# Vision tower: the first images loaded and embedded in two halves of their patch depth

## The edit

The first 32 images are loaded in two parts, pixel rows 0 to 7 and 8 to 15 of every patch, and the embedding weights in two parts (three blocks of 128 rows each) between them, all on SyncE's queue. The first four groups are packed, transposed and embedded as eight half groups: four upper halves, then four lower ones, each pair adding up in a bank of its own. The second images go on as four whole groups, so that there are 12 turns. Most small loads move from ScalarE's queue to the end of SyncE's. TensorE's warm-up waits for one constant alone and has 32 matmuls instead of 36. On VectorE the first packs stand ahead of the constants, `weight_scales` stands ahead of `embedded(1)`, and the packs of the second images come later.

```diff
+        TURNS = [(j, h) for h in range(2) for j in range(4)] + [(j, None) for j in range(4, 8)]
+        def space_free(n):
+            return (0, 0, 0, 0, 1, 2, 3, 4, 6, 8, 9, 10)[n]
...
@@ SyncE
-            load_images(0)
+            for i in range(2):
+                sp.dma_start(area_a[:, i * HW:(i + 1) * HW], xr[0][:, i * HW:(i + 1) * HW]).then_inc(x_in[i], 16)
+                sp.dma_start(tokw_sb[:, i * KH:(i + 1) * KH, :], tokw_rows[:, i * KH:(i + 1) * KH, :]).then_inc(tokw_in[i], 16)
             sp.dma_start(w_row[0:HALF, 0:6, :], ...)
             sp.dma_start(w_row[0:HALF, 6:8, :], ...)
-            load_images(1)
+            sp.dma_start(area_a[:, 2 * HW:4 * HW], xr[1]).then_inc(x_in[2], 16)
+            (then bs, ws, b_qkv, b_proj)
@@ TensorE
+            pe.wait_ge(consts, 1)
+            warm(32)
+            pe.wait_ge(consts, CONSTS)
...
+            def embed(n):
+                j, h = TURNS[n]
+                pe.wait_ge(xt_ready, n + 1)
+                if n in (0, 4):
+                    pe.wait_ge(tokw_in[n // 4], 16)
+                if j >= 4:
+                    pe.wait_ge(embed_done, (1, 2, 5, 6)[j - 4])
+                bank = 4 + (j if j < 4 else j % 2)
...
             turn_patches(0)
+            for n in range(8):
+                turn_patches(n + 1)
+                embed(n)
+            turn_patches(9)
             turn_normalised(0)            # now also waits for embed_done 4
+            embed(8)
+            turn_patches(10)
+            embed(9)
             turn_normalised(1)
             turn_normalised(2)
+            turn_patches(11)
+            embed(10)
             turn_weights(0)
             turn_weights(1)
+            embed(11)
@@ VectorE
             def embedded(j):
-                v.wait_ge(embed_psum, j + 1)
+                v.wait_ge(embed_psum, j + 5)
...
+            for n in range(0, 8, 2):
+                pack(n)
             v.wait_ge(consts, CONSTS)
...
-            pack(0)
-            pack(2)
             v.wait_ge(w_in, 32)
             mark(v.tensor_reduce(w_max[h96], wr, AX.X, ALU.max))
             v.wait_ge(tokb_in, 16)
             embedded(0)
             then(v.tensor_reduce(w_min[h96], wr, AX.X, ALU.min))
-            pack(4)
+            weight_scales()
             embedded(1)
-            v.wait_ge(small_in, 16 * 3)
+            embedded(2)
+            v.wait_ge(cls_in, 16)
             then(v.bn_stats(bn[:, NT - 1, :], pay[:, NT - 1, 0:C]))
             part_variance(0)
-            weight_scales()
-            embedded(2)
-            pack(6)
+            pack(8)
+            embedded(3)
+            pack(10)
             part_rows(0)
-            embedded(3)
@@ ScalarE
             pack(1)
             pack(3)
+            for n in range(4):
+                patches_out(n)
             pack(5)
             patches_out(4)
             pack(7)
+            for n in range(5, 8):
+                patches_out(n)
             round_weights(range(0, 2))
+            pack(9)
+            patches_out(8)
+            pack(11)
             round_weights(range(2, 5))
+            patches_out(9)
+            round_weights(range(5, 8))
```

More of the change, by code:

```diff
@@ L112, in vit_tower @@
         x_c = part(area_c, 0, [8, PATCH * SEG])
+        KH = KC // 2
+        x_h = [part(area_a, RA + 512 * i, [KH, 128]) for i in range(4)]
         x_t = [part(area_a, RA + 1024 * i, [KC, 128]) for i in range(2)]
@@ L235, in bank_b @@
             return ps[:, b, :].bitcast(BF16)
-        x_in = [sem(f"x_in{i}") for i in range(2)]
-        w_in, tokw_in, tokb_in, small_in, w1_in, w2_in, b1_in, b2_in = (sem(n) for n in ("w_in", "tokw_in", "tokb_in", "small_in", "w1_in", "w2_in", "b1_in", "b2_in"))
+        x_in, tokw_in = ([sem(f"{n}{i}") for i in range(k)] for n, k in (("x_in", 3), ("tokw_in", 2)))
+        cls_in = sem("cls_in")
+        w_in, tokb_in, small_in, w1_in, w2_in, b1_in, b2_in = (sem(n) for n in ("w_in", "tokb_in", "small_in", "w1_in", "w2_in", "b1_in", "b2_in"))
         consts = sem("consts")
@@ L297, in av_bank, with packed_part, images_of @@
             return b // (B // 2) * 4 + 2 * g + b % (B // 2) // AVI
+        TURNS = [(j, h) for h in range(2) for j in range(4)] + [(j, None) for j in range(4, 8)]
+        def space_free(n):
+            return (0, 0, 0, 0, 1, 2, 3, 4, 6, 8, 9, 10)[n]
+        def packed_part(n):
+            j, h = TURNS[n]
+            rows_of = slice(0, PATCH) if h is None else slice(h * PATCH // 2, (h + 1) * PATCH // 2)
+            return (x_c[:, j, :].rearrange("p (r s) -> p r s", s=SEG)[:, rows_of, :],
+                    x_sb[:, j // SIDE, rows_of, j % SIDE, :])
+        def images_of(n):
+            return n // 4
         GH = 4
@@ L302, in vit_tower @@
         W_TBANK = 6
-        V_PACKS, A_PACKS = (0, 2, 4, 6), (1, 3, 5, 7)
+        V_PACKS, A_PACKS = range(0, 12, 2), range(1, 12, 2)
         X_TW, QW = 2 * 1024, B * R
@@ L361, in _ @@
             xr = x.rearrange("(t b) (h r) w c -> t (b h) (r w c)", t=2, r=PATCH)
-            def load_images(t):
-                sp.dma_start(area_a[:, t * PATCH * IMG * CH:(t + 1) * PATCH * IMG * CH], xr[t]).then_inc(x_in[t], 16)
-            load_images(0)
+            tokw_rows = tok_w.rearrange("(c p) d -> p c d", p=128)
+            HW = PATCH // 2 * IMG * CH
+            for i in range(2):
+                sp.dma_start(area_a[:, i * HW:(i + 1) * HW], xr[0][:, i * HW:(i + 1) * HW]).then_inc(x_in[i], 16)
+                sp.dma_start(tokw_sb[:, i * KH:(i + 1) * KH, :], tokw_rows[:, i * KH:(i + 1) * KH, :]).then_inc(tokw_in[i], 16)
             sp.dma_start(w_row[0:HALF, 0:6, :], w_qkv.rearrange("(c p) d -> p c d", p=HALF)).then_inc(w_in, 16)
             sp.dma_start(w_row[0:HALF, 6:8, :], w_proj.rearrange("(c p) d -> p c d", p=HALF)).then_inc(w_in, 16)
-            load_images(1)
+            sp.dma_start(area_a[:, 2 * HW:4 * HW], xr[1]).then_inc(x_in[2], 16)
+            sp.dma_start(bs_row[:, :], bs.partition_broadcast(128)).then_inc(small_in, 16)
+            sp.dma_start(ws_sb[:, :, :], ws.rearrange("(k p) e -> p k e", p=HALF)).then_inc(small_in, 16)
+            sp.dma_start(bq_col[0:HALF, 0:6], b_qkv.rearrange("(c p) -> p c", p=HALF),
+                         allow_slow_non_contiguous=True).then_inc(bq_in, 16)
+            sp.dma_start(bq_col[0:HALF, 6:8], b_proj.rearrange("(c p) -> p c", p=HALF),
+                         allow_slow_non_contiguous=True).then_inc(bq_in, 16)
+            for t in range(3):
+                sp.wait_ge(x_in[t], 16)
             for t in range(2):
-                sp.wait_ge(x_in[t], 16)
-            sp.wait_ge(tokw_in, 16)
+                sp.wait_ge(tokw_in[t], 16)
             sp.wait_ge(w_in, 32)
@@ L399, in _ @@
             mark, _ = tally(consts)
+            mark(pool.memset(ones_b[:, :], 1.0))
             mark(pool.memset(ident[:, :], 0.0))
@@ L403, in _ @@
             mark(pool.memset(tri[:, :], 1.0))
-            mark(pool.memset(ones_b[:, :], 1.0))
             mark(pool.memset(magic_c, MAGIC))
@@ L438, in _ @@
             zeros = [X_TW + i * (QW - X_TW) // 4 for i in range(5)]
-            for i in range(3):
+            for i in range(4):
+                if i % 2 == 0:
+                    pool.wait_ge(packed_v, 2 + i)
                 zero_queries(zeros[i], zeros[i + 1])
-            pool.wait_ge(xt_psum, 2)
-            zero_queries(zeros[3], zeros[4])
             def rstd_of(i):
@@ L465, in _ @@
                 pool.tensor_tensor(token_part(2, i), as_parts(residue[i], i), token_part(1, i), ALU.subtract).then_inc(lo2_done, 1)
-            pool.wait_ge(embed_psum, 8)
+            pool.wait_ge(embed_psum, 12)
             zero_queries(0, X_TW)
@@ L506, in _ @@
         def _(pe):
-            pe.wait_ge(consts, CONSTS)
             def warm(n, bank=WARM_BANK):
@@ L512, in warm @@
                     pe.matmul(ps[:, bank, 0:128], ones_b[:, :], ones_b[:, :], start=True, stop=True)
-            warm(36)
+            pe.wait_ge(consts, 1)
+            warm(32)
+            pe.wait_ge(consts, CONSTS)
             def turn_weights(k):
@@ L522, in turn_weights @@
                 mm.then_inc(w_t_psum, 1)
-            def turn_patches(j):
-                if j in V_PACKS:
-                    pe.wait_ge(packed_v, V_PACKS.index(j) + 1)
-                else:
[L528 to L533, removed]
-                mm.then_inc(xt_psum, 1)
@@ L536, in embed, with turn_patches @@
[L536 to L544, removed]
+            def turn_patches(n):
+                j, h = TURNS[n]
+                if n in V_PACKS:
+                    pe.wait_ge(packed_v, V_PACKS.index(n) + 1)
+                else:
+                    pe.wait_ge(packed_a, A_PACKS.index(n) + 1)
+                if space_free(n):
+                    pe.wait_ge(xt_ready, space_free(n))
+                for k in range(KC) if h is None else range(KH):
+                    bank, at = (2 * (n % 2) + k // 4, k % 4) if h is None else (n % 4, k)
+                    k += (h or 0) * KH
```

(68 more changed lines are left out.)

## The computation

```python
# x: 64 images 64x64x3; patches of 16x16x3 = 768 values; 16 patches per image; width 192
x = x.reshape(B, hp, p, wp, p, C).transpose(0, 1, 3, 2, 4, 5).reshape(B, hp * wp, 768)
h = einsum('bnd,de->bne', x, W) + b                       # 1024 patches x 768 x 192
h = concatenate([cls_tok for every image, h], axis=1)      # 17 tokens
h = h + attention(layernorm(h))      # fake-quantised: global max and min of y, scores, o, projection
h = h + moe_ffn(layernorm(h))        # eight experts, top 1
```

## Baseline

| what | value |
|---|---|
| median of three runs | 225.63 us |
| profiled execution, its time / its span | 226.49 us / 224.4 us |
| TensorE / VectorE / ScalarE / GpSimd busy | 175.2 / 170.3 / 133.8 / 46.7 us |
| first group's pack (VectorE) starts | 7.40 us |
| first transposes start | 8.36 us |
| first embedding starts | 10.95 us |
| second images' first pack starts | 16.15 us |
| last embedding ends; its eviction starts | 32.80 us |

### Profiler output for the unedited kernel

One profiled execution on the slowest core, in us unless ns is written; L12 is line 12 of the kernel. 1 busy time (PEld: TensorE's weight loads), 2 busy tenths in 40 slices (PEclk: granted clock), 3 DMA queues, 4 the chain that ended last, 5 costly groups with the idle time before them and its releaser, 6 DMA issues.

```text
span 224.4 us, 4407 instructions
## 1 busy us (share of the span) xinstructions
PE 175.2 (78%) x1552; PEld 137.9 (61%) x1552; DVE 170.3 (76%) x439; ACT 133.8 (60%) x192; POOL 46.7 (21%) x71
## 2 busy tenths in 40 slices
PE   2999999997999652597937030988799999999960
PEld 2899996656999552496933030963565666666640
DVE  2588669997899899999979898835666676776640
ACT  0637854757699999966128312045767777777410
POOL 7413921700000000000000003375011122211111
PEclk9999999998555555569755555799999999999997
DMA  6979991002993000000019930022600000001000
GB/s 231 305 263 308 260 258 24 0 0 67 338 326 115 0 1 0 3 0 0 3 63 298 404 153 1 19 72 66 179 9 18 17 20 19 1 18 40 19 6 0
DMA packets 16789, 22.03 MB, mean 98 GB/s; under 512 B 1951, under 2 KB 15968, under 8 KB 16384
## 3 DMA queue, kind: packets, MB, share of 16 engines
q1 hardware_dynamic: 13616, 19.31, 27.6%
q0 software_dynamic: 992, 1.69, 2.3%
q10 hardware_dynamic: 2160, 0.75, 1.5%
HBM read 18.86 MB, written 3.24 MB: 98 GB/s over the span
## 4 chain that ended last, share of the span: by engine, by line
PE 54%; DVE 25%; ACT 10%; DMA 4%; issue 3%; POOL 1%; ACTq 1%; DVEq 0%; POOLq 0%
PE ps L805 10%; PE ps L543 7%; PE ps L783 7%; PE ps L650 5%; DMA area_d<-in_L_tok_W_dram 4%; PE ps L778 4%; PE ps L793 4%; ACT area_d L1467 3%; DVE small L936 3%; DVE small L937 3%; PE ps L636 3%; DVE small L931 2%; DVE small L932 2%; PE ps L685 2%; PE ps L763 2%
## 5 line engine op out<-in xcount | busy, mean ns | idle before, releaser
L1279 DVE TENSOR_TENSOR area_a<-ps,area_d 64x384 f32<-64x384 f32 x48 | 26.6, 555 | 8.5 <-PE ps L785 7.4
L805 PE MATMUL ps<-w_sb,area_a 128*64 x144 | 25.5, 327 | 2.0 <-issue 1.1
L807 PE MATMUL ps<-area_c,area_a 128*64 128x192 f32 x144 | 25.5, 327 | 0.0
L805 PEld LDWEIGHTS ps<-w_sb,area_a 128*64 128x64 f32 x144 | 19.6, 137 | 8.3 <-issue 6.1
L496 POOL DMA_INDIRECT out_dram<-area_a x12 | 11.7, 972 | 54.2 <-DVE area_a L1294 54.2
L668 PE MATMUL ps<-identb,area_a 96*102 96x96 bf16 x128 | 11.4, 264 | 11.7 <-ACT area_d L1467 9.5
L807 PEld LDWEIGHTS ps<-area_c,area_a 128*64 128x64 f32 x144 | 19.6, 137 | 0.0
L668 PEld LDWEIGHTS ps<-identb,area_a 96*102 96x102 bf16 x128 | 10.3, 179 | 12.8 <-ACT area_d L1467 9.9
L785 PE MATMUL ps<-area_a 128*64 128x384 f32 x48 | 18.1, 499 | 0.0
L783 PE MATMUL ps<-w_sb,area_a 128*64 x48 | 18.0, 499 | 0.0
L593 PE MATMUL ps<-w_sb,w_t 96*96 96x512 bf16 (+1 forms) x108 | 17.5, 313 | 0.0
(11 more groups left out here) (244 smaller groups left out, 438.9 us busy)
## 6 DMA issues: line engine op xcount, KB each, us to landing
w_sb<-in_L_ffn_W_dram SPq DMA_DIRECT2D x6, 768.0 KB, 9.5
area_a<-in_x_dram SPq DMA_DIRECT2D x2, 1536.0 KB, 10.2
w_sb<-in_L_ffn_W_dram SPq DMA_DIRECT2D x2, 1536.0 KB, 12.6
area_d<-in_L_ffn_b_dram SPq DMA_DIRECT2D x1, 3072.0 KB, 15.6
w_rest<-in_L_ffn_W_dram SPq DMA_DIRECT2D x2, 768.0 KB, 15.5
slots<-area_c SPq DMA_DIRECT2D x1, 1176.0 KB, 7.5
area_a<-slots SPq DMA_DIRECT2D x1, 784.0 KB, 4.6
area_c<-in_L_ffn_b_dram SPq DMA_DIRECT2D x1, 768.0 KB, 9.1
```

The source lines that it names most:

```text
L805: pe.matmul(ps[unit(0), Y_BANK, 0:C], h_t[k][:, f, unit(0)], w2_sb[:, even, f, :], start=f == 0, stop=f == FC - 1)
L807: mm = pe.matmul(ps[unit(1), Y_BANK, 0:C], h_t[k][:, f, unit(1)], w2_odd[k][:, f, :], start=f == 0, stop=f == FC - 1)
L1279: v.tensor_tensor(g_sb[k][unit(u), a * FH:(a + 1) * FH], ps[unit(u), 2 * k + a, 0:FH], b1_rows[unit(u), e[u], a * FH:(a + 1) * FH], ALU.ad ...
```

## A guess before measuring

The prediction took TensorE's chain to bound the kernel until VectorE's program order delays the ninth pack, cancelling the head start: 1.6 us lost gives 227.2 us, and 1.2 us for the fallen clock gives 228.4 us, range 226.3 to 231.0.

## On the chip

The kernel now needs 3.3% more time.

The changed kernel takes 234.71 us (median of four runs, 232.2 to 237.1) against 226.39 us (225.4 to 227.47): ratio 1.0331, 95% interval [1.0276, 1.0385]. It is slower by 3.3%, and the time lies above the predicted range. The profiled execution took 232.2 us with a span of 230.3 us; the one before had a span of 224.4 us.

A forecast was written before the change was run, and what follows sets the result against it.

The forecast's parts named there:

- VectorE's program order takes over: Ahead of the ninth pack: VectorE's queued work from 12.7 us ends at 19.05 us, TensorE idles from 15.3; 1.6 us lost.
- A half-depth embedding starts at about 6 us: Embedding start: halved loads allow this instead of 10.95 us, a head start worth 4 to 5 us, but not kept.
- the fifth half near 12.7 us: First images' embedding: VectorE's first group eviction waits for this half, and its sequence to the ninth pack is summed from there.
- A second loss is likely: TensorE after 3.8 us idle: granted clock falls, work at 1.2 GHz costs twice; 1.2 us, between nothing and 3 us.
- The kernel then takes 223.8 us: Strongest opposing case: ninth pack done as second images land near 16.1 us; only halved eighth embedding and image wait count.

## Afterwards

### Why the prediction was wrong

**The cause of the measured outcome.** VectorE's program order holds up TensorE. In the changed kernel the first pack of the second images (the ninth) stands behind the eviction of the fifth half embedding, a weight reduction, the weight scales, two more evictions and the class token's statistics. That sequence ran from 17.96 to 24.11 us; TensorE waited 3.71 us for it, then took 3.37 us at the lower clock for transposes and a half embedding that take 0.66 + 0.98 = 1.64 us at the full one, and the last embedding's eviction started at 40.56 us instead of 32.80 us. The runs bear it out: with all loads put back and only the engines' new order left, the kernel took 233.95 us against 225.85 us, as much as the whole change loses; with VectorE's sequence then rearranged, so that the ninth pack and the scales come ahead of the evictions, it took 230.2 us, and the last eviction moved from 42.75 to 36.65 us (0.75 us of it because TensorE had its full clock sooner in that trace). That order is so worth about 3.5 of the 8 us. The other 4 us stay with the rest of the halved order, of which 1.9 us are seen in the first halves at half speed and the rest isn't separated.

The late loads are a second bound right beside the first. VectorE waits for the later of two things, the attention weights' load or the fifth half embedding, and in the changed kernel these were through at 17.68 and 17.9 us. So the loads' share doesn't come on top: alone, with the engines as before, the new loads made the kernel about 4 us slower (230.2 us), with whole groups that wait for both halves of their images; but with all of them put back into the changed kernel the time stayed where it was. Whether they would cost time once VectorE's sequence is rearranged was not run.

Point by point:

- **"VectorE's program order takes over": right.** The sequence was summed to 6.35 us, from 12.7 to 19.05 us; it measured 6.15 us. TensorE's idle time was put at 3.8 us; it was 3.71 us.
- **"A half-depth embedding starts at about 6 us", and with it the fifth half near 12.7 us: wrong. This is the step that failed.** The first half embedding started at 9.25 us and the fifth half ended at 17.9 us, 5.2 us later than in the sum, and all behind it moved along: the next full embedding was put at 23.3 us without the clock's cost, and it started at 29.48 us. Two things were left out of that step.
  - The halved load didn't land sooner. 768 KB landed at 7.3 us where 1,536 KB had landed at 7.4 us. The prediction had no row for that start and let half the bytes take less time; but where the old loads moved 421 and 418 GB/s in the stretches from 3 to 4.5 and 4.5 to 6 us, the new ones moved 254 and 217 GB/s. And the attention weights behind them, for which the prediction kept no term, landed at 15.9 us instead of 11.5 us, so that VectorE couldn't have begun at 12.7 us in any case: its first weight reduction ended at 17.68 us.
  - The first halves ran at half speed. The warm-up ended at 4.6 us and TensorE idled for 3.17 us until 7.8 us; the first half embedding then took 2.21 us where a later one took 0.98 us, and about 3.2 us were lost up to 13.9 us by this sum: 1.51 + 2.21 + 0.64 + 1.76 against 0.66 + 0.98 + 0.33 + 0.98 us. These two bounds stood side by side; in another trace, with the ninth pack moved forward by one edit, TensorE was at full speed from 11.2 us on, and the fifth half's eviction still started at 18.2 us, behind the weights.
- **"A second loss is likely", the clock behind the idle time: right, a little small.** It was put at 1.2 us. The transposes and the half embedding behind the gap took 1.54 and 1.83 us instead of 0.66 and 0.98 us, 1.73 us; with the gap filled by unused matmuls the last eviction came 1.5 us earlier. The Trainium skill, "TensorE: Matmul & The Clock Gate", section "Part 1: The HAM clock gate", says that the throttled clock is the default and that activity releases it; the trace agrees, with a granted clock of 0.59 between 24 and 28 us behind the 3.71 us of idle time, and 1.00 there with the gap filled.
- **"The kernel then takes 223.8 us", the way to the other side: didn't come about.** It needed VectorE to be through by 16.1 us; the second images themselves landed only near 19.7 us, and the pack ended at 24.11 us.
- **The sum.** Predicted 228.4 us, range 226.3 to 231.0; measured 234.7 us. The forecast was for a slower kernel, and the missing 6.3 us are close to the 5.2 us of the late start. The last embedding was 7.8 us late, the profiled execution as a whole 5.9 us (it was the fastest of the four), and the median 8.3 us. Most of what came back in the profiled one is the clock in the next stage: it falls behind a thin stretch of TensorE, at 54.6 us before and at 64.8 us after, when less of that stage's work was left to run at half speed. From the last eviction to the first score matmul (62.2 us before, 67.7 us after) it took 29.4 us before and 27.1 us after. With all loads put back and the order kept that stretch took 29.7 us, and with TensorE's gap filled 28.8 us. A delay ahead of such a stage can so be returned in part, and a gain lost; by how much differs from trace to trace, and the other executions of the changed kernel took 233.9 to 237.1 us.

### What to carry to other kernels

Where work is cut finer so that it can start earlier, write down each engine's program order around the seam and look for the item that feeds the next stage: here a 0.55 us pack stood behind 5.6 us of other work, and rearranging that sequence, with the loads as before, gave back about 3.5 us of the 8 that were lost. A start time for smaller loads has to come from a row with loads of that size on that queue, and their landing counts for everything queued behind them as well. And a busy engine whose work is thinned out or put off may lose its clock: here the work behind the gap took 3.37 us instead of 1.64 us. A gain in one stage has to be followed to the end of the kernel, since a later fall of the clock can take it back.

### What was unexpected of the hardware

- **Half the bytes, no earlier landing.** Busy time by stretch (the DMA share and GB/s are the last two columns), before, after, and with the embedding weights and small loads back on ScalarE's queue:

```profile
3.00:4.50 1.50, 0.22 (x3) 0.23 (x4) 0.21 (x2) 0.00 (x0) 1.43 (x10) 1.00 1.00 421
4.50:6.00 1.50, 1.50 (x17) 1.50 (x16) 1.46 (x3) 0.00 (x0) 1.50 (x2) 1.00 1.01 418
```

```profile
3.00:4.50 1.50, 1.50 (x16) 1.37 (x13) 0.00 (x0) 0.07 (x1) 1.15 (x9) 1.00 0.80 254
4.50:6.00 1.50, 0.14 (x2) 0.00 (x0) 0.00 (x0) 0.00 (x0) 0.00 (x0) 1.00 0.69 217
```

```profile
3.00:4.50 1.50, 1.50 (x16) 1.37 (x13) 0.00 (x0) 0.00 (x0) 1.15 (x9) 1.00 0.99 336
4.50:6.00 1.50, 0.09 (x2) 0.00 (x0) 0.31 (x2) 0.00 (x0) 0.00 (x0) 1.00 1.04 391
```

  With everything on one queue the DMA engines were busy for 0.80 and 0.69 of the time and moved 254 and 217 GB/s; with two queues they were busy for 0.99 and 1.04 and moved 336 and 391 GB/s, with the images in the same halves. SyncE also needed 2.12 us to issue one of its loads, and issued the second images' load at 6.22 us instead of 2.24 us. The first half image's load was issued at 0.79 us in both, so its later landing isn't its own issue time. The Trainium skill, "DMA: Bandwidth & Descriptors", section "Issuing engines are not separate DMA queues", says that issuing from several engines saves only the sequencer's time to issue, which is usually small. Here the second queue brought the first half image 1.6 us and the attention weights 2.2 us earlier; the measurement decides. What of the attention weights' 2.2 us is issue time no run here separates.
- **How little idle time costs the clock.** 2.03 us of idle time, with the ninth pack moved forward, were followed by half-speed transposes (1.54 us for six), and so were 1.40 us amid thin work, with the warm-up put back (0.85 us for three). Nothing here shows that the idle time by itself is what counts.
- **In the changed kernel's profile the granted clock reads 1.00 in all stretches up to 13 us, although the matmuls there take twice their time** (three transposes 0.64 us at 11.5 us, 0.33 us at 13.9 us). With the embedding weights on ScalarE's queue it reads 0.50 from 8 to 14 us, with the same halves just as slow (0.64 us for three transposes). Up to 13 us of the changed kernel the durations are to be trusted, not this column.
